# Eight weight loads of a transformer block: issued by GpSimd in pairs instead of by SyncE

## Chip, cores and metric

The kernel runs on all 8 cores of one Trainium2 chip. Each core works on one of the 8 sequences of the batch, with its own copy of the weights, and no core talks to another. The metric is device time in microseconds of the slowest core.

## What is computed

One block of a transformer for 512 tokens of 320 features per sequence: self-attention, cross-attention over a context of 512 x 192, and a gated feed-forward layer, each with a layer norm ahead and a residual behind.

```python
h1 = _ln(x, n1_g, n1_b)
x = _attn(h1, h1, q1, k1, v1, o1_w, o1_b, heads) + x          # 20 heads of 16
h2 = _ln(x, n2_g, n2_b)
x = _attn(h2, context, q2, k2, v2, o2_w, o2_b, heads) + x
h3 = _ln(x, n3_g, n3_b)
proj = h3 @ ff_w1 + ff_b1                                      # 320 -> 2 x 1280
a, g = jnp.split(proj, 2, axis=-1)
ff = a * jax.nn.gelu(g, approximate=False) @ ff_w2 + ff_b2     # 1280 -> 320
return ff + x
```

All is float32. The kernel splits each float32 operand into a rounded high part and a remainder ("hi" and "lo") and sums three products.

## The kernel before

**Stages.** After a start (loads, first norm, keys, queries, values) come 80 slots, `SLOTS = PHASES * H`: four phases of 20 heads. Phases 0 and 1 are self-attention on the first and the second half of the tokens, phases 2 and 3 cross-attention on the same halves. Then comes the feed-forward layer, first for one half, then for the other. In a slot TensorE makes the transposed scores of one head (line 560, two pairs of two matmuls), ScalarE the exponentials (line 812), and TensorE, some slots later, the outputs of a group of four heads (line 579). Seven slots ahead TensorE makes the same scores the other way (line 547, the "smax" step) and VectorE takes their maxima (line 993, into `nm`). Once a group is complete, TensorE transposes the maxima (line 592), ScalarE copies them (line 819) and SyncE puts them by DMA as a row into `qs` (`place_max`, line 1278). The scores of a group of four wait for that copy (line 556).

**Blocks between phases.** While phase p runs, what phase p - 1 left is finished: outputs scaled, projected, added (line 1032), normalized, transposed, made into features (`whole`, then `h`) and, in the first two blocks, into new queries. The tables `PE_AT`, `ACT_AT` and `DVE_AT` say at which half slot each step stands. GpSimd's share is written out by hand as a loop over q (lines 1239 to 1255): `outputs_by_dma`, `norm`, `normalize`, `features_lo` (line 1194), for q < 2 the stacking copies by DMA (line 313), `add_bias` (line 1204), and parts of the split of the feed-forward weights (`wa_part`, line 1237). After `features_lo` VectorE does the remainder of the last chunk of features (`feature_lo`, line 980), then goes on with maxima.

**The feed-forward weights.** `wa` (3 chunks of 128 rows x 2560) comes into `war` in six parts of 640 KB, `wb` (1280 x 320) into `wbr` in two parts of 800 KB. ScalarE rounds the parts of wa at the slots in `WA_AT` (line 842); the remainders of parts 0 to 2 are GpSimd's (line 1237), those of parts 3 to 5 VectorE's (line 1072, after slots 14, 15 and 19 of phase 3). The first feed-forward products (`pair_of`, from slot 77) wait for them. `wb` is rounded by ScalarE in the feed-forward stage (line 932).

**Who issues.** Every engine works through its own program in order. The eight loads are in SyncE's program: in the loop over slots, at the places in `WA_LOAD_AT` and `WB_LOAD_AT`. SyncE stands in that order between `place_max`, `store_outputs`, `gather` and `spread`, and each of these waits for another engine first. SyncE's transfers go by the hardware queue q1, those of GpSimd (so far only the stacking copies) by the software queue q0; both run on the same 16 DMA engines.

Of the kernel before, what the change touches and what calls it, by code (L numbers as in the profile page):

```python
# [26 lines left out]
H, DH = 20, 16  # L27
F = 4 * D
EPS = 1e-5
SCALE = DH ** -0.5  # L30
NT = N // P
HALF = N // 2
HT = HALF // P
DC, CC, MC = 3, 2, F // P
# [23 lines left out]
TILES = ["k2A", "k2B", "k2C", "qA", "kA", "qB", "kB", "qkC", "q0A", "q0B", "q0C", "q1A", "q1B", "q1C"]  # L58


WA_LOAD_AT = ((1, 7), (1, 16), (2, 19), (3, 0), (3, 4), (3, 6))
WA_AT = ((2, 6), (2, 9), (3, 6), (3, 7), (3, 11), (3, 13))
WEIGHTS_AT = (4, 9, 17)
WA_LO_AT = (14, 15, 19)
WB_LOAD_AT = (10, 19)

FF_FIRST_AT = ((SLOTS - 3, 1), (SLOTS - 2, 1), (SLOTS - 1, 1))

# [50 lines left out]
def build_program():  # L119
# [14 lines left out]
    wa_in = dram("wa", [P, DC, 2 * F])  # L134
    wb_in = dram("wb", [P, MC, D])
# [31 lines left out]
    war = ff_raw[1]  # L167
# [134 lines left out]
    def stack(queue, t, side, parts=(0, 1)):  # L302

        n = TILES.index(t)
        w = t[-1]
        heads, h0 = (4, 16) if w == "C" else (8, 8 * "AB".index(w))
        first = R64 if t == "qkC" and side else 0
        pairs = slice(h0 // 2, (h0 + heads) // 2)
        to = (ks2 if t[:2] == "k2" else ks1) if side else qs
        for part in parts:  # L310
            queue.wait_ge(*((sq_lo, n + 1) if part else (sq_hi, n + 1)))
            for term in [k for k, p in enumerate(K_PARTS if side else Q_PARTS) if p == part]:
                queue.dma_start(to[term:P:TERMS, pairs, tile_cols(t)].bitcast(F32),
                                sq_of(t, part).bitcast(F32)[first:first + DH * heads, :]).then_inc(
                                    stacked[t][1 if side else 2 if part else 0], 16)
# [850 lines left out]
    @block.gpsimd  # L1166
    def _(pool):
        def weight_lo(k):
            _, hi, lo, raw = SPLITS[k]
            pool.wait_ge(w_hi, k + 1)  # L1170
            nc.gpsimd.tensor_tensor(lo[:, :, :], raw[:, :, :], hi[:, :, :], ALU.subtract).then_inc(w_lo, 1)

        def norm(e):
            ts = slice(0, NT) if e == 0 else slice(HT * ((e - 1) % 2), HT * ((e - 1) % 2) + HT)
            pool.wait_ge(stats_ready, 2 * e + 2)
            nc.gpsimd.tensor_tensor(rstd[:, ts], vareps[:, ts], neghalf[:, ts], ALU.pow).then_inc(rstd_ready, 1)  # L1176
            pool.wait_ge(rstd_ready, e + 1)
            nc.gpsimd.tensor_tensor(nmr[:, ts], negmean[:, ts], rstd[:, ts], ALU.mult).then_inc(nmr_ready, 1)

        def normalize(e):  # L1180

            pool.wait_ge(nmr_ready, e + 1)
            if e:
                pool.wait_ge(t_ready, DC * e)
            T = HT * ((e - 1) % 2) + 1 if e else NT - 1
            for to, a in ((0, 0), (D, 2 * P)):
                nc.gpsimd.tensor_scalar(xn_of(e, T)[:, to:to + D - a], xs[:, T, a:D], rstd[:, T:T + 1],
                                        nmr[:, T:T + 1], ALU.mult, ALU.add).then_inc(xn_next_ready, 1)

        def features_lo(e):  # L1190

            for c in range(DC - 1):
                pool.wait_ge(h_hi, h_value(e, c))
                nc.gpsimd.tensor_tensor(h2[:, c, cols_of(e - 1)], whole_of(e, c), h1[:, c, cols_of(e - 1)],
                                        ALU.subtract).then_inc(h_lo_next, 1)

        def add_bias(e):

            tiles = range(NT) if e == 0 else range(HT * ((e - 1) % 2), HT * ((e - 1) % 2) + HT)
            pool.wait_ge(xn_ready, 2 * (NT - 1) + 2 * e)  # L1200
            pool.wait_ge(xn_next_ready, 2 + 2 * e)
            pool.wait_ge(bias_loaded[(e + 1) // 2], 16)
            for T in tiles:
                nc.gpsimd.tensor_tensor(xs[:, T, :], xs[:, T, :], bias[:, :],
                                        ALU.add).then_inc(bias_added, 1)

        def outputs_by_dma(q):

            pool.wait_ge(o_placed, 16 * (q + 1))
            pool.wait_ge(rs_placed, 16 * (q + 1))  # L1210
            nc.gpsimd.tensor_tensor(ot[:, :], ot[:, :], rsb[:, :], ALU.mult).then_inc(on_scaled, 1)
            pool.wait_ge(on_rounded[0], q + 1)
            nc.gpsimd.tensor_tensor(onl[:, 0, :], ot[:, :], onh[:, 0, :], ALU.subtract).then_inc(on_split[0], 1)  # L1213

        nc.gpsimd.memset(ident[:, :], 0.0).then_inc(ident_zero, 1)
        nc.gpsimd.memset(neghalf[:, :], -0.5).then_inc(ident_zero, 1)
        pool.wait_ge(ident_zero, 2)
        nc.gpsimd.affine_select(out=ident[:, :], in_=ident[:, :], compare_op=ALU.not_equal, fill=1.0, base=0,
                                pattern=[[-1, P]], channel_multiplier=1).then_inc(ident_ready, 1)
        nc.gpsimd.memset(ks1[:, :, :].bitcast(F32), 1.0).then_inc(ones_made[0], 1)  # L1220
        norm(0)
        normalize(0)
        for c in range(1, DC):
            pool.wait_ge(wqk_hi, c + 1)
            wqk_part(nc.gpsimd, c).then_inc(wqk_lo[1], 1)
        weight_lo(0)
        weight_lo(1)
        pool.wait_ge(ones_made[0], 1)
        stack(pool, "kA", 1)
        add_bias(0)  # L1230
        for k in (2, 3, 4):
            weight_lo(k)

        def wa_part(k):
            c, cols = k // 2, slice((k % 2) * F, (k % 2) * F + F)
            pool.wait_ge(wa_hi, k + 1)
            nc.gpsimd.tensor_tensor(wal[:, c, cols], war[:, c, cols], wah[:, c, cols], ALU.subtract).then_inc(wa_lo[0], 1)

        for q in range(PHASES):
            outputs_by_dma(q)  # L1240
            if q == 3:
                break
            norm(1 + q)
            normalize(1 + q)
            features_lo(1 + q)
            if q < 2:
                stack(pool, f"q{q}A", 0, (1,))
                stack(pool, f"q{q}B", 0)
                stack(pool, f"q{q}C", 0)
            add_bias(1 + q)  # L1250
            if q == 1:
                wa_part(0)
                wa_part(1)
            if q == 2:
                wa_part(2)

        def u_lo(r, f):
            k = MC * r + f
            pool.wait_ge(u1_ready, k + 1)
            nc.gpsimd.tensor_tensor(u2[:, f, :], u[:, k % 4, :], u1[:, f, :], ALU.subtract).then_inc(u2_ready, 1)  # L1260

        for f in range(MC):
            u_lo(0, f)
            if f == FF_AT["norm"]:
                norm(4)
                normalize(4)
        features_lo(4)
        add_bias(4)
        for f in range(MC):
            u_lo(1, f)  # L1270
# [3 lines left out]
    def _(sp):  # L1274
# [52 lines left out]
        for i in range(SLOTS):  # L1327
            p, l = i // H, i % H
            if maxima_group(i):
                place_max(maxima_group(i))  # L1330
            if p in (1, 2) and l == SP_AT["stack A"]:
                stack(sp, f"q{p - 1}A", 0, (0,))
            if l == SP_AT["gather"]:
                gather(p)
            if l == SP_AT["spread"]:
                spread(p)
            for G in range(max(0, i // GH - 2), i // GH):
                if GH * G + pv_at(G % NG)[NT - 1] // 2 + 1 == i and G % NG < STORED:
                    store_outputs(G)
            if p in (1, 3) and l == 0:  # L1340
                sp.wait_ge(bias_added, NT if p == 1 else 2 * NT)
                sp.dma_start(bias[:, :], bias_in[:, (p + 1) // 2, :]).then_inc(bias_loaded[(p + 1) // 2], 16)
            if (p, l) in WA_LOAD_AT:
                k = WA_LOAD_AT.index((p, l))
                if k == 0:

                    sp.wait_ge(v_evac, 2 * NT)
                if k == 2:

                    sp.wait_ge(tile_ready, len(TILES))  # L1350
                c, cols = k // 2, slice(k % 2 * F, k % 2 * F + F)
                sp.dma_start(war[:, c, cols], wa_in[:, c, cols]).then_inc(wa_loaded[k], 16)
            if p == 3 and l in WB_LOAD_AT:

                k = WB_LOAD_AT.index(l)
                fs = slice(k * MC // 2, (k + 1) * MC // 2)
                sp.wait_ge(st_ready, 2 * (3 * H + 8))
                sp.dma_start(wbr[:, fs, :], wb_in[:, fs, :]).then_inc(wb_loaded[k], 16)
        for T in range(NT):
            sp.wait_ge(y_ready, T + 1)  # L1360
            sp.dma_start(y_out[:, T, :], xs[:, T, :]).then_inc(y_stored, 16)
# [52 lines left out]
```

## Time and profile before

| | us |
|---|---|
| three runs | 287.06, 287.45, 297.33 |
| median | 287.45 |
| profiled execution, span of the slowest core (core 0) | 284.9 |
| spans of the other cores | 274.5 to 284.9 |
| TensorE busy | 253.3 (89%) |
| VectorE, ScalarE, GpSimd busy | 175.6, 163.9, 88.6 |

The profiled execution is known by its span alone; the runs' times also hold what lies around the span. In the rows PE is TensorE, DVE VectorE, ACT ScalarE, POOL GpSimd and SPq SyncE's queue. A row of the timeline has the start in us, the duration, engine, line, operation, what it writes and reads, how many were merged, and in brackets the idle time before it and what ended it. "PEclk" is the granted clock of TensorE as a share of full speed (2.4 GHz). The program is the same on all cores; their spans differ with the granted clock, whose mean is 0.928 on core 0 and 0.969 on core 2.

### The profile page before, as it was taken

How to read it: one execution, taken by the hardware profiler on the slowest of the kernel's cores; microseconds unless marked ns; L12 is line 12 of the kernel's file. 1: busy time of each engine (PE TensorE's matmuls, PEld its weight loads, DVE VectorE, ACT ScalarE, POOL GpSimd, SP SyncE). 2: the span in 40 equal slices, each digit the busy share in tenths (PEclk: the TensorE clock that was granted, in tenths of full speed). 3: DMA queues.
4: the chain of work that ended last, by engine and by line, in shares of the span. 5: the costliest groups of instructions: out<-in, count | busy, mean ns of one | idle time of the engine just before them, and what ended most of it. 6: DMA issues, size and time to landing. Idle time of an engine off the chain costs nothing.

```text
span 284.9 us, 6573 instructions; the slowest of 8 cores (274.5 to 284.9 us)
## 1 busy us (share of the span) xinstructions
PE 253.3 (89%) x1895; PEld 176.5 (62%) x1895; DVE 175.6 (62%) x330; ACT 163.9 (58%) x310; POOL 88.6 (31%) x103
## 2 busy tenths in 40 slices
PE   0179998999999998999999999898899699999995
PEld 0167775655546574544747444565447599999994
DVE  6874567878887962968597294979900337642121
ACT  8374225888876758537487743779753555323321
POOL 7547500302310254011035911105410135743232
PEclk9999998699999999978699995999658899999999
DMA  6999905000202125100003306334140000010001
GB/s 163 279 360 300 339 1 111 3 20 23 66 1 73 42 69 148 60 19 3 2 22 100 80 1 229 93 95 135 28 149 2 0 0 2 0 42 8 2 1 46
DMA packets 12697, 22.21 MB, mean 78 GB/s; under 512 B 3656, under 2 KB 7192, under 8 KB 12664
## 3 DMA queue, kind: packets, MB, share of 16 engines
q1 hardware_dynamic: 11848, 19.57, 22.1%
q0 software_dynamic: 816, 2.23, 2.4%
q8 instruction: 17, 0.28, 0.4%
q14 instruction: 16, 0.13, 0.2%
HBM read 12.08 MB, written 1.74 MB: 48 GB/s over the span
## 4 chain that ended last, share of the span: by engine, by line
PE 79%; DVE 7%; issue 6%; ACT 3%; DMA 3%; SPq 0%; POOL 0%; DVEq 0%; ACTq 0%; POOLq 0%
PE ps L321 24%; PE ps L547 16%; PE ps L579 16%; PE ps L560 9%; PE ps L737 6%; DVE nm L993 4%; DMA wk2r<-wk 3%; PE ps L592 3%; PE ps L518 2%; PE ps L496 1%; PE ps L600 1%; ACT pr L812 1%; PE ps L608 1%; DVE h L973 1%; DVE h L980 1%
## 5 line engine op out<-in xcount | busy, mean ns | idle before, releaser
L993 DVE TENSOR_REDUCE nm<-ps 128x1 f32<-128x512 f32 x160 | 102.6, 684 | 33.8 <-PE ps L547 32.7
L812 ACT ACTIVATE pr<-ps 128x512 f32<-128x512 f32 x160 | 89.0, 598 | 41.5 <-PE ps L560 38.4
L547 PE MATMUL ps<-ks,qs 63*128 63x512 f32 x160 | 69.6, 486 | 3.6 <-DVE nm L993 1.9
L560 PE MATMUL ps<-qs,ks 64*128 64x256 f32 x320 | 72.2, 337 | 0.1
L560 PEld LDWEIGHTS ps<-qs,ks 64*128 64x128 f32 x320 | 49.2, 205 | 10.9 <-issue 9.8
L579 PE MATMUL ps<-pr,v 128*17 128x256 f32 x640 | 52.7, 426 | 2.7 <-ACT pr L812 2.1
L547 PEld LDWEIGHTS ps<-ks,qs 63*128 63x128 f32 x160 | 29.1, 196 | 34.0 <-issue 33.6
L321 PE MATMUL ps<-h,wah 128*128 128x256 f32 x200 | 38.9, 290 | 0.0
L321 PEld LDWEIGHTS ps<-h,wah 128*128 128x128 f32 x200 | 31.8, 197 | 1.4 <-issue 1.3
L910 ACT ACTIVATE gate<-ps,small_sb 128x256 f32<-128x256 f32 x20 | 9.4, 474 | 29.7 <-PE ps L321 29.7
L321 PE MATMUL ps<-h,wal 128*128 128x256 f32 x120 | 26.1, 287 | 0.0
L1260 POOL TENSOR_TENSOR u<-u 128x256 fp32r<-128x256 f32 x20 | 17.9, 902 | 24.7 <-ACT u L918 24.7
L579 PEld LDWEIGHTS ps<-pr,v 128*17 128x17 f32 x640 | 13.2, 100 | 18.1 <-issue 9.5
L321 PEld LDWEIGHTS ps<-h,wal 128*128 128x128 f32 x120 | 20.8, 198 | 0.0
L737 PE MATMUL ps<-wbh,u 128*128 128x320 f32 x80 | 19.8, 312 | 0.2 <-POOL u L1260 0.2
L1120 DVE SCALAR_TENSOR_TENSOR u<-ps,small_sb,gate 128x256 f32<-128x256 f32 x10 | 4.8, 481 | 21.6 <-ACT gate L910 16.8
L1176 POOL TENSOR_TENSOR stat<-stat 128x2 f32<-128x2 f32 (+1 forms) x5 | 3.9, 781 | 43.5 <-DVE stat L960 43.5
L1159 DVE SCALAR_TENSOR_TENSOR u<-ps,small_sb,gate 128x256 f32<-128x256 f32 x10 | 4.8, 484 | 19.5 <-PE ps L321 19.5
L321 PE MATMUL ps<-c,wk2h 128*128 128x512 f32 x9 | 4.3, 495 | 13.0 <-DVE wk2l L1045 13.0
L737 PEld LDWEIGHTS ps<-wbh,u 128*128 128x128 f32 x80 | 13.9, 188 | 0.7 <-issue 0.7
L737 PE MATMUL ps<-wbl,u 128*128 128x320 f32 x40 | 12.4, 309 | 0.0
L1213 POOL TENSOR_TENSOR onl<-ot,onh 128x256 fp32r<-128x256 f32 x4 | 2.9, 727 | 30.1 <-ACT onh L836 30.1
(127 smaller groups left out, 345.2 us busy)
## 6 DMA issues: line engine op xcount, KB each, us to landing
war<-wa SPq DMA_DIRECT2D x6, 640.0 KB, 4.9
wbr<-wb SPq DMA_DIRECT2D x2, 800.0 KB, 4.7
outs<-onraw SPq DMA_DIRECT2D x8, 128.0 KB, 2.1
qs<-sq POOLq DMA_DIRECT2D x8, 128.0 KB, 2.7
wqk1r<-wqk SPq DMA_DIRECT2D x3, 320.0 KB, 9.8
qs<-sq SPq DMA_DIRECT2D x7, 128.0 KB, 2.3
ks<-sq_v SPq DMA_DIRECT2D x3, 256.0 KB, 4.8
ks<-sq_pr SPq DMA_DIRECT2D x3, 256.0 KB, 3.3
```

What stands on the lines that cost most here:

```text
L321: ins = nc.tensor.matmul(out, l, r, start=(n == 0), stop=(n == len(todo) - 1))
L518: ins = nc.tensor.transpose(features_in(e, c)[:, k * P:k * P + P], xn_of(e, T)[:, c * P:c * P + P], ident[:, :])
L547: nc.tensor.matmul(ps[:, turn_bank("smax", i, qt), :], qs[rows_of(h, STACK), h // 2, toks], keys_of(p)[0][rows_of(h, STACK), h // 2, :], s ...
L560: ins = nc.tensor.matmul(ps[:, scores_bank(i, pair), (kt % 2) * HALF:(kt % 2) * HALF + HALF], keys_of(p)[0][rows_of(h, ROWS), h // 2, kt * ...
L579: ins = nc.tensor.matmul(ps[32 * j:32 * j + DH + 1, OB, 0:HALF], v[:, kt, GH * g + j, :], pr_pairs[kt // 2][:, i % RINGS[kt // 2], kt % 2, :],
L592: ins = nc.tensor.transpose(ps[0:GH, turn_bank("maxima", G), qt * P:qt * P + P], nm[:, G % 2, qt, :], ident[:, :])
L737: ins = nc.tensor.matmul(ps[:, ACC[r] + t, 0:D], uu[:, f, toks], wt[:, f, :], start=(f == 0 and n == 0), stop=(f == MC - 1 and n == 2))
L812: nc.scalar.activation(pr_pairs[pair][:, i % ring, :, :].rearrange("p k n -> p (k n)"), ps[:, scores_bank(i, pair), :], ACT.Exp, scale=SCA ...
L910: nc.scalar.activation(gate[:, k % 2, :], ps[:, ff_bank(k, 1), 0:HALF], ACT.Gelu, bias=b1[:, MC + f:MC + f + 1]).then_inc(gate_ready, 1)
L993: nc.vector.tensor_reduce(nm[:, G % 2, qt, row:row + 1], ps[:, turn_bank("smax", i, qt), :], AX_X, ALU.max, negate=True).then_inc(smax_use ...
L1120: nc.vector.scalar_tensor_tensor(out=u[:, k % 4, :], in0=ps[:, ff_bank(k, 0), 0:HALF], scalar=b1[:, f:f + 1], in1=gate[:, k % 2, :], op0=A ...
L1260: nc.gpsimd.tensor_tensor(u2[:, f, :], u[:, k % 4, :], u1[:, f, :], ALU.subtract).then_inc(u2_ready, 1)
```

## The change

SyncE no longer issues the eight loads. GpSimd issues them in four pairs from its loop over q: parts 0 and 1 of wa in the first block, behind the stacking copies and ahead of `add_bias`; parts 2 and 3 at the same place of the second block; parts 4 and 5 behind `outputs_by_dma(2)`; both parts of wb behind `features_lo` of the third block and ahead of `add_bias`. The waits for the space that a load overwrites go along.

```diff
-WA_LOAD_AT = ((1, 7), (1, 16), (2, 19), (3, 0), (3, 4), (3, 6))
-WB_LOAD_AT = (10, 19)
@@ GpSimd
+        def wa_load(k):
+            if k == 0:
+                pool.wait_ge(v_evac, 2 * NT)
+            if k == 2:
+                pool.wait_ge(tile_ready, len(TILES))
+            c, cols = k // 2, slice(k % 2 * F, k % 2 * F + F)
+            pool.dma_start(war[:, c, cols], wa_in[:, c, cols]).then_inc(wa_loaded[k], 16)
+
+        def wb_load(k):
+            fs = slice(k * MC // 2, (k + 1) * MC // 2)
+            if k == 0:
+                pool.wait_ge(st_ready, 2 * (3 * H + 8))
+            pool.dma_start(wbr[:, fs, :], wb_in[:, fs, :]).then_inc(wb_loaded[k], 16)
+
         for q in range(PHASES):
             outputs_by_dma(q)
+            if q == 2:
+                wa_load(4)
+                wa_load(5)
             if q == 3:
                 break
             norm(1 + q)
...
                 stack(pool, f"q{q}C", 0)
+            if q == 0:
+                wa_load(0)
+                wa_load(1)
+            if q == 1:
+                wa_load(2)
+                wa_load(3)
+            if q == 2:
+                wb_load(0)
+                wb_load(1)
             add_bias(1 + q)
@@ SyncE, in the loop over slots
-            if (p, l) in WA_LOAD_AT:
-                k = WA_LOAD_AT.index((p, l))
-                if k == 0:
-
-                    sp.wait_ge(v_evac, 2 * NT)
-                if k == 2:
-
-                    sp.wait_ge(tile_ready, len(TILES))
-                c, cols = k // 2, slice(k % 2 * F, k % 2 * F + F)
-                sp.dma_start(war[:, c, cols], wa_in[:, c, cols]).then_inc(wa_loaded[k], 16)
-            if p == 3 and l in WB_LOAD_AT:
-
-                k = WB_LOAD_AT.index(l)
-                fs = slice(k * MC // 2, (k + 1) * MC // 2)
-                sp.wait_ge(st_ready, 2 * (3 * H + 8))
-                sp.dma_start(wbr[:, fs, :], wb_in[:, fs, :]).then_inc(wb_loaded[k], 16)
```

## Rows read from the trace of the kernel before

**Rows 1.** The page: granted clock in 40 slices of 7.12 us; shares of the chain.
```profile
PEclk9999998699999999978699995999658899999999
PE 79%; DVE 7%; issue 6%; ACT 3%; DMA 3%; SPq 0%; POOL 0%; DVEq 0%; ACTq 0%; POOLq 0%
```

**Rows 2.** TensorE's waits: for whom, us in total, times, longest; of eleven rows.
```profile
PE ps L321 <- DVE wk2l L1045: 13.0, 1, 13.0
...
PE ps L579 <- issue: 0.2, 1, 0.2
```

**Rows 3.** Tiles war and wbr: ns min/median/max, first and last start; one reader's timeline.
```profile
L1352 SPq DMA_DIRECT2D war<-wa x6: 352/398/450, 89.6 to 186.1; - x6
L842 ACT ACTIVATE wah<-war x6: 1261/1264/1273, 139.0 to 203.8; 128x1280 fp32r<-128x1280 f32 x6
...
DMA to landing us min/median/max: 4.1/4.9/5.5
L1358 SPq DMA_DIRECT2D wbr<-wb x2: 335/372/410, 195.2 to 206.7; - x2
L932 ACT ACTIVATE wbh<-wbr x2: 1529/1530/1531, 233.2 to 239.3; 128x1600 fp32r<-128x1600 f32 x2
...
198.87 1.27 ACT L842 ACTIVATE wah<-war 128x1280 fp32r<-128x1280 f32 x1
```

**Rows 4.** Line 313 on GpSimd: its own DMA issues, ns min/median/max.
```profile
L313 POOL DMA_DIRECT2D qs<-sq x14: 529/548/636, 104.7 to 157.0; - x14
```

**Rows 5.** Timeline of GpSimd, second and third block.
```profile
172.86 0.72 POOL L1211 TENSOR_TENSOR ot<-ot,rsb 128x256 f32<-128x256 f32 x1 [7.88 <-DMA rsb<-inverses]
...
191.75 0.72 POOL L1176 TENSOR_TENSOR stat<-stat 128x2 f32<-128x2 f32 x1 [11.49 <-DVE stat L960]
...
196.60 1.48 POOL L1194 TENSOR_TENSOR h<-whole,h 128x256 fp32r<-128x256 f32 x2 [2.50 <-DVE h L973]
198.04 1.87 POOL L1204 TENSOR_TENSOR xs<-xs,bias_sb 128x320 f32<-128x320 f32 x2
199.87 2.90 POOL L1237 TENSOR_TENSOR wal<-war,wah 128x1280 fp32r<-128x1280 f32 x1
```

**Rows 6.** Timeline of VectorE, second and third block.
```profile
150.51 0.42 DVE L980 TENSOR_TENSOR h<-whole,h 64x256 fp32r<-64x256 f32 x1
...
198.11 1.07 DVE L980 TENSOR_TENSOR h<-whole,h 64x256 fp32r<-64x256 f32 x1
...
201.73 2.39 DVE L1072 TENSOR_TENSOR wal<-war,wah 128x1280 fp32r<-128x1280 f32 x1
...
204.21 2.82 DVE L1072 TENSOR_TENSOR wal<-war,wah 128x1280 fp32r<-128x1280 f32 x2
```

**Rows 7.** Timeline of TensorE, third block; by stretch: length, busy, granted clock, DMA.
```profile
200.06 0.47 PE L547 MATMUL ps<-ks,qs 63*128 63x512 f32 x1 [1.12 <-DVE nm L993]
...
213.15 0.80 PE L321 MATMUL ps<-h,wah 128*128 128x256 f32 x2
199.00:201.00 2.00, 0.94 (x11) 1.00 0.23 68
```

**Rows 8.** Core 2: TensorE and VectorE in the same part of the program.
```profile
194.71 0.47 PE L547 MATMUL ps<-ks,qs 63*128 63x512 f32 x1 [1.12 <-DVE nm L993]
...
203.64 0.50 PE L321 MATMUL ps<-h,wah 128*128 128x256 f32 x2
198.87 2.82 DVE L1072 TENSOR_TENSOR wal<-war,wah 128x1280 fp32r<-128x1280 f32 x2
```

**Rows 9.** Timelines of SyncE, TensorE and VectorE: small copies and who uses them.
```profile
109.00 0.57 SPq L1278 DMA_DIRECT2D qs<-rows  x1
110.98 0.73 PE L560 MATMUL ps<-qs,ks 64*128 64x256 f32 x6
...
154.06 0.63 SPq L1287 DMA_DIRECT2D sums<-onraw  x1
156.65 0.25 DVE L1002 RECIPROCAL inv<-sums 128x16 f32<-128x16 f32 x1 [0.17 <-DMA sums<-onraw]
```

## Prediction

> **What bounds the kernel now.** I read the page first. In its chain of work TensorE holds 79% of the span, VectorE 7% and DMA 3%, and that 3% is the load of wk2 at the very start [rows 1]. So late DMA shows nowhere after the start-up. The second view is TensorE's list of waits: the first of its eleven entries belongs to the start, the last is 0.2 us in all, and none names a DMA [rows 2]. No load of a feed-forward weight is waited for. The third view is the rows of the moved loads and their readers: the six parts of wa are issued from 89.6 to 186.1 us and rounded by ScalarE from 139.0 to 203.8; wb is issued at 195.2 and 206.7 and read from 233.2 [rows 3]. The loads are early by tens of us, or by about ten at the end.
>
> One more thing sets the time. The granted clock falls to its lower level (1.2 GHz, shown as 0.50) in four stretches of this core, around slices 7, 17 to 19, 24 and 28 to 31 of the page [rows 1]. I come back to the last.
>
> **Taken from SyncE.** Eight issues: six of about 0.40 us and two of about 0.37 [rows 3], so 6 x 0.40 + 2 x 0.37 = 3.1 us. SyncE spends its time waiting for results of other engines, and no engine waits for a SyncE issue in [rows 2], so I count 0. From below: had TensorE waited for a copy of maxima queued behind a load, a DMA entry would stand there; so the gain is at most that last entry, 0.2 us.
>
> **Given to GpSimd.** It already issues copies of its own; fourteen took 0.53 to 0.64 us each [rows 4]. A pair then costs 2 x 0.55 = 1.1 us of GpSimd. The bounds: a pair as cheap as SyncE's, 0.8 us; at the dearest row, 2 x 0.64 = 1.3. There are four places.
> - After the stacking copies in the first and second block, ahead of add_bias. What is behind it on GpSimd is add_bias and (second block) two wal parts, and then GpSimd is idle for 7.88 us until rsb lands [rows 5]; the first block has no wal parts there and a longer idle. 1.1 us disappears in it.
> - After outputs_by_dma of the third block: GpSimd is idle from there for 11.49 us until stat comes at 191.75, so from 180.3 [rows 5]. Hidden.
> - After features_lo of the third block, ahead of add_bias and the wal part (lines 1204, 1237). This one changes something.
> The new waits cost nothing: v_evac is long reached, all tiles are done once the stacking copies have been issued, and the count of st_ready belongs to the scores before slot 68, while features_lo of that block runs at slot 70.
>
> **The one gain.** At 196.60 GpSimd does features_lo (1.48 us), and directly behind it, at 198.04, add_bias for 1.87 [rows 5]. VectorE's subtraction at line 980 starts at 198.11, beside add_bias, and takes 1.07 us. The same instruction one block earlier, where GpSimd has stacking copies ahead and is idle, takes 0.42 [rows 6]. So the collision costs 1.07 - 0.42 = 0.65 us, and TensorE's line 547 stands behind it: its 1.12 us wait, ended by VectorE's nm, is at 200.06 [rows 7]. After the change the two issues lie at about 198.1 to 199.2, and when add_bias starts, line 980 has been over since 198.11 + 0.42 = 198.53. The 1.12 us wait becomes 0.47, and the next slots move by 0.65, since TensorE here follows VectorE. The bounds: if the issues themselves hold VectorE as add_bias does, line 980 lasts up to 0.42 + 1.1 = 1.52, a loss of 0.45; if not, a gain of 0.65. No row shows a VectorE instruction with two SBUF inputs beside a GpSimd issue. I take the gain, because the issue reads no tensor and GpSimd's arithmetic is what ran beside both slow rows.
>
> The Trainium skill (SBUF — State Buffer, section "SBUF: two separate sides") has a VectorE instruction with two SBUF inputs wait for a GpSimd instruction that reads SBUF, and its summary adds that one which only writes is no hindrance. By that the sum is the -0.65, as an issue writes descriptors only; by the same page's sentence that either of the two engines holds the ports for a whole instruction, an issue that did count would make it the +0.45.
>
> **What moves late behind it.** Add_bias and the wal part of GpSimd start 1.1 us later, at 199.2 and about 201.0. VectorE's own three wal parts (line 1072) then start at 201.73 - 0.65 = 201.08, and the first collides with GpSimd's part as it does now (2.39 us; the last two take 1.41 each) [rows 6]. If all four go one after another, that is 201.0 + 2.90 + 3 x 1.41 = 208.1, against 204.21 + 2.82 = 207.03 now. Even if VectorE held the issues up until its last wal part is over, GpSimd's would end at 207.03 + 1.87 + 2.90 = 211.8. All are wanted by the first feed-forward matmul at 213.15 [rows 7], or 212.5 after the shift. 4 us are left, so it costs nothing on this core. On core 2, where the clock stays up there, the same matmul is at 203.64 and VectorE's parts end at 198.87 + 2.82 = 201.69 [rows 8]. By the same sum (its third block is 200.06 - 194.71 = 5.35 us earlier) they would end at 208.1 - 5.35 = 202.8, and the matmul would be wanted at 203.0: just hidden.
>
> **The transfers.** One load of 640 KB lands 4.9 us after issue in the middle of [rows 3]; a pair back to back takes at most 9.8. The latest is the third pair, issued at 180.3 and landed by about 190; its parts are wanted at 198.9 and 203.8. The wb pair, from 198.1, lands by about 208 and is read at 233.2. All arrive in time: 0. Beside them run SyncE's small copies, the maxima above all. One is issued at 109.00, and TensorE wants it in slot 36, at the end of the group of six scores that starts at 110.98 and takes 0.73 [rows 9], some 2.5 us later; the same recurs at slots 56 and 76. Another small copy, sums, issued at 154.06 while GpSimd's stacking copies are in flight, released VectorE at 156.65: 2.6 us under load [rows 9]. The stacking copies load the engines at slot 36 and 56 already now, and TensorE shows no wait there, so I take 0; the price when that fails is a rival below.
>
> **Sum.** 0 (SyncE) + 0 (GpSimd) - 0.65 (line 980) + 0 (wal) + 0 (transfers) = -0.65 us. The profiled execution spans 284.9 us; 284.25 after. Its own time outside the span isn't given; the median of the three runs, 287.45, is 2.55 above it, so the forecast is 284.25 + 2.55 = 286.8 us. Own range, with 0.3 us of the 0.39 by which the two lowest runs differ to either side: 286.5 to 287.1.
>
> **Rivals.**
> - *The clock stays up in the last block.* In 199 to 201 us TensorE is busy 0.94 of 2.00, the emptiest stretch near, and then the clock falls (slices 28 to 30 of the page) [rows 1, 7]. Core 2, with the same 1.12 us wait, kept its upper level: from that wait to the first feed-forward matmul it took 203.64 - 194.71 = 8.93 us, core 0 took 213.15 - 200.06 = 13.09 [rows 7, 8]. With 0.65 us less idle the fall might not come on the slowest core: 4.2 us more, so 286.8 - 4.2 = 282.6. Against: 0.47 us of the hole stay, core 2 had the whole hole and no fall, so that it alone doesn't decide, and one core without its fall leaves seven others. Chance 0.15.
> - *Maxima held back (the other side).* If a maxima copy has to wait for the whole pair that GpSimd put in front, issued at about the same time, it lands after 9.8 us and is wanted after 2.5: TensorE stops for 7.3 us at slot 36, and as long at slot 56, +14.6 in all: 286.8 + 14.6 = 301.4. It decides once a copy lands later than those 2.5 us. For it: SyncE's order put these loads behind the maxima and GpSimd's doesn't. Against: the 2.6 us under load [rows 9], which is hardly more than 2.5. Chance 0.06. The mild form, one us each at slots 36, 56 and 76, gives 286.8 + 3.0 = 289.8; chance 0.10. By the Trainium skill (DMA: Bandwidth & Descriptors, section "Queues, rings and completion order") an engine turns from one queue to the next after each packet, so that a copy would wait for a packet and not for the pair; no row shows a load of this size in GpSimd's queue.
> - *The issue holds line 980 itself.* The +0.45 above: 287.45 + 0.45 = 287.9. For it: it is the same engine in the same place; against: it reads no tensor. Chance 0.10.
>
> **How the numbers follow.** Forecast 0.56, clock 0.15, maxima whole 0.06, mild 0.10, issue holds line 980 0.10, other 0.03. The range reaches from the clock case less the 0.39 of scatter, 282.2, to the mild form, 289.8, and leaves out about 0.1. Two per cent (5.7 us), about what can be told from no change here, is 281.7 and 293.2. Faster by that needs the clock case and another 0.9 us besides: 0.08. Slower: the whole-maxima case and part of the rest, 0.07. The likeliest case is "within" with or without its gain. Within: 0.85.
>
> **What would show it.** Line 980 of the third block at 0.42 us, the 1.12 us wait of line 547 down to about 0.5 on every core; GpSimd's issues at 0.55 us; wah and wbh never ended by a DMA; no wait of TensorE on line 560 at slots 36, 56, 76. I am wrong if line 980 stays near 1.07, if the issues last several us, or if the clock falls in other places than now on the slowest core, which outweighs everything counted here.

## The result and the profile after

| | us |
|---|---|
| before, median beside it | 287.61 |
| after, median of four runs (297.31 to 300.36) | 298.78 |
| after / before | 1.0404, 95% interval 1.0267 to 1.0542 |
| profiled execution after, span of the slowest core (core 3; core 3 before: 284.0) | 295.6 |

The change costs 11.2 us where I forecast 0.65 us less; 298.78 lies outside the range of 282.2 to 289.8. Here and below a median takes all runs of a kernel, while a ratio takes the fast ones only (it leaves out runs in which one die's cores ran at a lower clock than the other's or that were over 1.5% above the fastest), so it can differ from the quotient of two medians.

In the changed kernel the lines that stay have numbers lower by 2 on TensorE, ScalarE and VectorE: line 558 is 560 of before, 545 is 547, 978 is 980, 991 is 993. `place_max` issues at line 1302, GpSimd's loads at 1243 (wa) and 1249 (wb).

The page of after: granted clock in 40 slices of 7.39 us, the chain's shares, the group of line 558 (busy, mean ns, idle time before and who ended most of it), and the moved loads (KB each, median us to landing).

```profile
PEclk9999997599999998557799997799955799999999
...
PE 75%; DMA 7%; DVE 6%; issue 6%; ACT 4%; POOL 0%; ACTq 0%; DVEq 0%; SPq 0%; POOLq 0%
...
L558 PE MATMUL ps<-qs,ks 64*128 64x256 f32 x320 | 76.2, 348 | 6.0 <-DMA qs<-rows 5.3
...
war<-wa POOLq DMA_DIRECT2D x6, 640.0 KB, 5.7
wbr<-wb POOLq DMA_DIRECT2D x2, 800.0 KB, 6.7
```

DMA was 3% of the chain and is 7%; 3% are a load at the start, as before, and 3% are `qs<-rows`, the copy of the maxima. The granted clock is at 5, 5, 7, 7 in slices 16 to 19 (118 to 148 us), where before had 9, 7, 8, 6 on core 0 [rows 1]. TensorE's waits say for what (us in total, times, longest):

```profile
PE ps L558 <- DMA qs<-rows: 5.3, 2, 3.7
...
PE ps L545 <- DVE nm L991: 1.0, 3, 0.5
```

The first row didn't exist before [rows 2]: TensorE waits for the maxima that SyncE copies into `qs`. The second is the predicted gain: this wait was up to 1.12 us [rows 7]. Both can be followed in the timelines of core 3: GpSimd, SyncE, TensorE.

```profile
106.16 3.83 POOL L311 DMA_DIRECT2D qs<-sq  x7 [3.17 <-ACT sq L781]
109.98 1.12 POOL L1243 DMA_DIRECT2D war<-wa  x2
111.12 1.71 POOL L1202 TENSOR_TENSOR xs<-xs,bias_sb 128x320 f32<-128x320 f32 x2
...
166.70 1.13 POOL L1243 DMA_DIRECT2D war<-wa  x2
...
207.56 1.16 POOL L1249 DMA_DIRECT2D wbr<-wb  x2
...
210.39 2.90 POOL L1235 TENSOR_TENSOR wal<-war,wah 128x1280 fp32r<-128x1280 f32 x1
```
```profile
110.46 0.56 SPq L1302 DMA_DIRECT2D qs<-rows  x1
...
130.14 0.54 SPq L1302 DMA_DIRECT2D qs<-rows  x1
...
166.73 0.56 SPq L1302 DMA_DIRECT2D qs<-rows  x1
```
```profile
112.43 0.73 PE L558 MATMUL ps<-qs,ks 64*128 64x256 f32 x4
116.84 0.76 PE L558 MATMUL ps<-qs,ks 64*128 64x256 f32 x2 [3.67 <-DMA qs<-rows]
...
208.94 0.47 PE L545 MATMUL ps<-ks,qs 63*128 63x512 f32 x1 [0.48 <-DVE nm L991]
...
216.15 0.76 PE L558 MATMUL ps<-qs,ks 64*128 64x256 f32 x2 [1.60 <-DMA qs<-rows]
```

The first pair is issued at 109.98, the maxima for slot 36 at 110.46, half a us behind it. TensorE is ready for them at 116.84 - 3.67 = 113.17, which is 2.7 us after the issue. The chain of waits has the copy itself:

```profile
110.46 6.14 DMA qs<-rows
116.60 0.24 issue
116.84 0.76 PE ps L558 x2
```

4 KB landed after 6.14 us. The DMA view of core 3 over 105 to 120 us (40 slices of 0.375 us: share of the 16 engines, GB/s; then issues with their median us to landing) shows what it shared the engines with:

```profile
DMA  0003768889977666000056898799999654100000
GB/s 0 0 0 109 240 224 295 279 219 325 309 262 251 153 186 153 0 0 0 0 96 177 287 341 218 300 396 369 374 402 372 201 148 156 41 0 0 0 0 0
...
war<-wa POOLq DMA_DIRECT2D x2, 640.0 KB, 6.5
...
inverses<-inv SPq DMA_DIRECT2D x1, 8.0 KB, 6.7
```

Between 111.0 and 112.5 us nothing moves, though the pair is issued; from 112.5 the engines are busy, mostly at 7 tenths and more, and the copy lands at 116.60, when that share falls. On the eight cores the copy took 4.5 to 6.1 us. The 8 KB of inverses behind it took 6.7 us too.

**Where the time went.** SyncE's copy for slot 36 and the next one are marks in both kernels. Core 3 of before, SyncE's timeline:

```profile
109.25 0.57 SPq L1278 DMA_DIRECT2D qs<-rows  x1
...
120.99 0.53 SPq L1278 DMA_DIRECT2D qs<-rows  x1
```

Before, 120.99 - 109.25 = 11.74 us; after, 130.14 - 110.46 = 19.68: 7.94 us more. The wait is 3.67 of them. The other 4.27 lie in the granted clock of the stretch behind the wait. The rows of stretches show it (length, busy time of TensorE, its weight loads, VectorE, ScalarE and GpSimd, granted clock, DMA share, GB/s), first between the two marks, before and after:

```profile
109.25:120.99 11.74, 10.65 (x93) 5.65 (x85) 6.68 (x12) 7.76 (x15) 1.24 (x2) 1.00 0.26 79
```
```profile
110.46:130.14 19.68, 16.00 (x94) 7.65 (x86) 6.94 (x12) 7.96 (x15) 2.35 (x4) 0.66 0.24 79
```

For nearly the same matmuls TensorE is busy 5.35 us longer (16.00 - 10.65), while its idle time grows by only 2.59, from 1.09 to 3.68: before, it stood still for 1.09 us here for other reasons. So 4.27 is the least that the clock costs. The same rows for 115 to 135 us, before and after:

```profile
115.00:135.00 20.00, 18.77 (x116) 9.80 (x115) 15.47 (x31) 9.88 (x21) 1.46 (x2) 0.83 0.03 9
```
```profile
115.00:135.00 20.00, 18.16 (x81) 9.12 (x82) 10.02 (x18) 6.02 (x11) 0.73 (x1) 0.54 0.14 49
```

0.54 is nearly all at the lower level (1.2 GHz), and TensorE gets 81 matmuls through instead of 116. In this execution all eight cores have the wait at slot 36 (2.0 to 3.7 us) and 0.50 to 0.57 in these 20 us; before, no core waits there and none is under 0.83. Of the 11.6 us by which core 3's span grew, 1.21 lie ahead of slot 36 (110.46 - 109.25) and 7.94 here. The remaining 2.45 come later; 1.60 of them may be the wait at slot 76.

VectorE in the third block:

```profile
207.65 0.42 DVE L978 TENSOR_TENSOR h<-whole,h 64x256 fp32r<-64x256 f32 x1
...
210.62 4.02 DVE L1070 TENSOR_TENSOR wal<-war,wah 128x1280 fp32r<-128x1280 f32 x1
...
214.73 2.82 DVE L1070 TENSOR_TENSOR wal<-war,wah 128x1280 fp32r<-128x1280 f32 x2
```

The instruction that took 1.07 us beside add_bias [rows 6] takes 0.42, on every core. The wal parts end at 217.55.

### The profile page after: what moved, and what is told of

Read it like the earlier page. It is cut to its first block, busy times and chain, and to the rows that moved or that the text cites. A ratio compares the mean times of both kernels' runs of the same rounds, so it can differ in the third digit from the quotient of the medians.

```text
span 295.6 us, 6572 instructions; the slowest of 8 cores (283.0 to 295.6 us)
## 1 busy us (share of the span) xinstructions
PE 260.9 (88%) x1895; PEld 179.9 (61%) x1895; DVE 176.9 (60%) x330; ACT 164.3 (56%) x310; POOL 93.4 (32%) x111
## 4 chain that ended last, share of the span: by engine, by line
PE 75%; DMA 7%; DVE 6%; issue 6%; ACT 4%; POOL 0%; ACTq 0%; DVEq 0%; SPq 0%; POOLq 0%
PE ps L319 21%; PE ps L545 17%; PE ps L577 15%; PE ps L558 9%; PE ps L735 6%; DMA qs<-rows 3%; DMA craw<-ctx_t 3%; PE ps L590 2%; DVE nm L991 2%; PE ps L516 2%; DMA ks<-sq_v 1%; PE ps L598 1%; PE ps L494 1%; ACT pr L810 1%; PE ps L606 1%
## 5 line engine op out<-in xcount | busy, mean ns | idle before, releaser
L558 PE MATMUL ps<-qs,ks 64*128 64x256 f32 x320 | 76.2, 348 | 6.0 <-DMA qs<-rows 5.3
L545 PE MATMUL ps<-ks,qs 63*128 63x512 f32 x160 | 73.4, 516 | 2.6 <-DVE nm L991 1.0
L558 PEld LDWEIGHTS ps<-qs,ks 64*128 64x128 f32 x320 | 52.5, 215 | 17.2 <-issue 15.8
L577 PE MATMUL ps<-pr,v 128*17 128x256 f32 x640 | 55.1, 443 | 0.9 <-ACT pr L810 0.4
L545 PEld LDWEIGHTS ps<-ks,qs 63*128 63x128 f32 x160 | 30.9, 211 | 34.3 <-issue 33.9
L1209 POOL TENSOR_TENSOR ot<-ot,rsb 128x256 f32<-128x256 f32 x4 | 2.9, 727 | 35.0 <-DMA rsb<-inverses 35.0
```

Source lines behind the costliest of these rows:

```text
L545: nc.tensor.matmul(ps[:, turn_bank("smax", i, qt), :], qs[rows_of(h, STACK), h // 2, toks], keys_of(p)[0][rows_of(h, STACK), h // 2, :], s ...
L558: ins = nc.tensor.matmul(ps[:, scores_bank(i, pair), (kt % 2) * HALF:(kt % 2) * HALF + HALF], keys_of(p)[0][rows_of(h, ROWS), h // 2, kt * ...
L577: ins = nc.tensor.matmul(ps[32 * j:32 * j + DH + 1, OB, 0:HALF], v[:, kt, GH * g + j, :], pr_pairs[kt // 2][:, i % RINGS[kt // 2], kt % 2, :],
```

## Experiments

Theory: the first pair is put on the DMA engines just ahead of the maxima for slot 36, the copy lands behind it, TensorE waits, and the clock falls. Rivals: GpSimd as issuer (its software queue), the traffic as such wherever it lies, the other pairs, or the clock alone. Unless said otherwise an experiment starts from the kernel before, and none leaves out any work. "Wait" is TensorE's for the maxima, "clock" the granted one over 115 to 135 us, both by core of the profiled execution.

| | before beside it, median us | median us | ratio, 95% interval | wait at slot 36 | clock |
|---|---|---|---|---|---|
| first pair alone | 287.31 | 296.15 | 1.0309, 1.0214 to 1.0404 | 2.0 to 3.4 (cores 4 to 7) | 0.50 to 0.54 (cores 4 to 7) |
| second pair alone | 287.31 | 286.75 | none | none | 0.89 to 1.00 |
| wb pair alone | 287.31 | 289.69 | 1.0060, 0.9962 to 1.0157 | none | 0.83 to 1.00 |
| SyncE issues the first pair ahead | 287.31 | 298.53 | 1.0380, 1.0272 to 1.0489 | 2.5 to 4.2 | 0.50 to 0.57 |
| no load moved, maxima late | 288.58 | 297.19 | 1.0346, 1.0198 to 1.0495 | 3.4 to 3.7 | 0.50 to 0.54 |
| all pairs behind the maxima | 288.58 | 286.75 | 0.9961, 0.9918 to 1.0004 | none | 0.83 to 1.00 |
| first pair behind add_bias | 288.58 | 288.31 | 0.9984, 0.9909 to 1.0058 | none | 0.83 to 1.00 |
| one part in the first place | 288.58 | 296.98 | 1.0298, 0.9984 to 1.0612 | none to 2.8 | 0.50 to 0.97 |

**1. One pair at a time.** In each, one pair moves to GpSimd and SyncE keeps the other loads.

```diff
...
+            if q == 0:          # second kernel: q == 1, parts 2 and 3; third: q == 2, wb
+                wa_load(0)
+                wa_load(1)
             add_bias(1 + q)
```

> Only parts 0 and 1 of wa are issued by GpSimd, in the first block; the other six loads stay with SyncE at their old places. Late-maxima theory: the pair stands in the DMA engines just ahead of the maxima for slot 36, whose copy lands about 6 us after its issue, TensorE waits 2 to 3.7 us for it on all or nearly all cores, the clock stays at 0.50 from about 118 to 135 us, and nearly the whole loss is here: 294 to 298 us. Third-block theory (the loss comes from what moved around the wb pair and the wal parts): no wait for qs<-rows, about 287.5 us.

> Only parts 2 and 3 of wa are issued by GpSimd, in the second block. Late-maxima theory: a wait at slot 56 of 0 to 1.9 us, by how the pair and the copy meet, and a small loss or none, 287 to 291 us. If every pair on GpSimd costs the same, a loss of a third to a half of the whole, 291 to 293 us.

> Only the two parts of wb are issued by GpSimd, in the third block. Late-maxima theory: the subtraction of the last feature chunk takes 0.42 us instead of 1.07, line 547 waits 0.48 instead of 1.12, the maxima for slot 76 come up to 1.6 us late where the clock is at its upper level: 286 to 289 us. Third-block theory: most of the loss is here, 294 to 298 us.

The first pair alone costs 296.15 - 287.31 = 8.8 us, with the wait at slot 36 and the low clock behind it. The wb pair makes some cores wait 0.9 to 2.1 us at slot 76 and its ratio can't be told from 1. The second pair makes three cores wait at slot 56, 0.8, 1.8 and 0.9 us. Its median is 0.6 below that of before beside it (287.31), but its five runs reach from 285.92 to 292.23 and gave no interval; see experiment 7.

**2. The same order, SyncE as issuer.** SyncE issues parts 0 and 1 right ahead of the maxima for slot 36; GpSimd issues no load.

```diff
+            if (p, l) == (1, 13):
+                sp.wait_ge(mt_ready, maxima_group(i) + 1)
+                for k in (0, 1):
+                    ...
+                    sp.dma_start(war[:, c, cols], wa_in[:, c, cols]).then_inc(wa_loaded[k], 16)
             if maxima_group(i):
                 place_max(maxima_group(i))
...
```

> GpSimd issues nothing new. SyncE issues parts 0 and 1 of wa itself, right ahead of the maxima for slot 36 (in its slot 33); the rest is as before. If what counts is a large pair ahead of the copy in the DMA engines, whichever queue it is in: the copy lands 6 us or more after its issue (behind the pair in the same queue, up to 9.8), TensorE waits 3.5 to 7 us, and the time is 294 to 300 us. If it is GpSimd's own queue that holds SyncE's copies up: a wait below 1 us and 287 to 289 us.

The loss is there again, 1.0380. I had expected a wait of 3.5 to 7 us; it was 2.5 to 4.2. SyncE's timeline and the chain of core 5, one of the two slowest:

```profile
111.13 0.83 SPq L1334 DMA_DIRECT2D war<-wa  x2
112.07 0.57 SPq L1278 DMA_DIRECT2D qs<-rows  x1
```
```profile
112.07 5.52 DMA qs<-rows
```

So neither GpSimd as issuer nor its queue is needed. The Trainium skill (DMA: Bandwidth & Descriptors, section "Issuing engines are not separate DMA queues") says that transfers started by different engines end up on the same 16 engines and interleave there. These runs agree in that the issuer makes no difference to the copy: behind the pair it took 4.5 to 6.1 us on the eight cores with GpSimd as issuer and 4.5 to 6.2 with SyncE.

**3. Late maxima without a load.** No load moves. SyncE waits for two small copies of its own, which nothing reads, and then issues the maxima.

```diff
...
+            if (p, l) == (1, 13):
+                sp.wait_ge(mt_evac, maxima_group(i) + 1)
+                for k in range(2):
+                    sp.dma_start(idle_out, small_in[:, 0:2 * NT]).then_inc(idle_done, 16)
+                    sp.wait_ge(idle_done, 16 * (k + 1))
```

> No load is moved: all eight stay with SyncE at their old places. SyncE only waits out two small DRAM-to-DRAM copies, about 2 us each, before it issues the maxima for slot 36, so that this one copy lands some 4 us late while the DMA engines carry nothing extra. If TensorE's wait for the maxima and the fall of the clock behind it are the loss: a wait of 2.5 to 4 us at slot 36, the clock at 0.50 for most of 115 to 135 us, 294 to 298 us. If the traffic of the loads costs something of its own besides the wait: only the wait itself is lost, 290 to 291 us.

The chain of the slowest core:

```profile
111.06 2.16 DMA idle<-small
...
113.29 2.10 DMA idle<-small
...
115.52 1.70 DMA qs<-rows
...
117.45 0.76 PE ps L562 x2
```

With nothing ahead of it the maxima copy takes 1.70 us, but it starts 4.5 us late, and that alone gives 1.0346, every core at 0.50 to 0.54. So late maxima suffice, without any load beside them.

**4. The pairs moved, the order kept.** Two kernels. The first is the changed one with all eight loads on GpSimd, the first, second and wb pair only once a maxima copy has landed, and add_bias of the third block waits for line 980. In the second only the first pair moves, behind add_bias.

```diff
...
             add_bias(1 + q)
+            if q < 2:
+                pool.wait_ge(max_placed[1 - q], 16 * (5 + 3 * q))
+                wa_load(2 * q)
+                wa_load(2 * q + 1)
...
```
```diff
...
             add_bias(1 + q)
+            if q == 0:
+                wa_load(0)
+                wa_load(1)
```

> GpSimd issues all eight loads as in the change, but the first, second and last pair only once the maxima copy of slot 33, 53 and 73 has landed (a wait on that copy's semaphore), behind add_bias and, in the third block, behind the wal part; add_bias of the third block waits for the subtraction of the last feature chunk. Late-maxima theory: no wait of TensorE for qs<-rows, the subtraction takes 0.42 us, 286 to 288 us. If GpSimd's queue itself slows SyncE's copies or loads on GpSimd cost otherwise: 291 us or more.

> As the run with the first pair alone on GpSimd, but the pair stands behind add_bias instead of ahead of it, so it is issued some 1.7 us later and about 1.2 us after the maxima copy instead of 0.5 us before it. Late-maxima theory: the copy's own pieces are ahead of the pair then, the wait falls to 0 to 1 us, 286 to 289 us. If any pair near the copy holds it up, whatever the order: a wait of 1.5 us or more and 292 to 296 us.

Neither shows a loss. In the second the timelines of SyncE and GpSimd on core 3 have the order turned round:

```profile
108.75 0.56 SPq L1295 DMA_DIRECT2D qs<-rows  x1
```
```profile
109.95 1.13 POOL L1245 DMA_DIRECT2D war<-wa  x2
```

The pair is issued 1.20 us behind the maxima, where the change has it 0.48 ahead. These 1.7 us decide, and pairs of loads that come behind the maxima do no harm that shows. The first of the two, with the predicted gain in it, has the lowest ratio of all, but its interval still reaches 1.0004.

**5. Half the traffic.** Only part 0 at the first place.

```diff
...
+            if q == 0:
+                wa_load(0)
             add_bias(1 + q)
```

> Only part 0 of wa is issued by GpSimd at the first place, ahead of add_bias; part 1 and the rest stay with SyncE. Late-maxima theory with a delay that grows with what stands ahead of the copy: 640 KB instead of 1280 KB, the copy lands about 4 us after issue instead of 6, a wait of 0.5 to 1.5 us, and 288 to 292 us, by whether the clock falls behind so short a wait. If the first 640 KB already make the whole delay: 2 to 3.7 us of wait and 294 to 298 us.

The copy in the chain of core 3:

```profile
110.59 4.35 DMA qs<-rows
```

On the seven cores that wait for it the copy takes 3.8 to 5.3 us, so 640 KB ahead of it still held it. Waits are 1.3 to 1.9 us on six cores, 2.8 on one and none on another. The clock is at 0.50 to 0.57 on five cores and at 0.91 to 0.97 on the other three, two of which waited 1.5 us. The slowest core is one where it fell, which may be why the median is nearly that of the whole pair. I had expected a wait of 0.5 to 1.5 us and 288 to 292 us, so the theory did worse here than its rival; the interval just reaches 1.

**6. Length and place of the wait.** The kernel of experiment 3 with one small copy instead of two, and the same kernel with its two copies ahead of the maxima for slot 56.

```diff
-                for k in range(2):
+                for k in range(1):
```
```diff
-            if (p, l) == (1, 13):
+            if (p, l) == (2, 13):
```

> No load moves. SyncE waits for one small copy of its own to land before it issues the maxima for slot 36; with two such copies (2.16 and 2.10 us) TensorE waited 3.5 us there, and the time was 1.0346 of before. With one, TensorE's wait should be about 3.5 - 2.1 = 1.4 us. Theory (the clock is the larger part of the loss, and falls after a wait long enough): as with one part of wa in front, waits of 1.3 to 1.5 us let the clock fall on some cores and not on others, so the slowest core loses most of the 9 us: 292 to 297. Rival (the loss follows the length of the wait): 1.4/3.5 of the loss of 10, so about 4 us, 291 to 292. Rival (below some length nothing falls): the wait alone, 1.4 us, 289.

> No load moves. SyncE waits for two small copies of its own to land before it issues the maxima for slot 56, twenty slots after the place where the same two copies cost 10 us. TensorE should wait about 3.5 us at slot 56. Theory (what counts is the length of the wait, not the place): the clock falls to 0.50 behind slot 56 as it did behind slot 36, and the time is 295 to 298. Rival (slot 36 is a place of its own, and slot 56 takes such a wait): only the wait, about 3.5 us, 291, with the clock behind slot 56 as in the kernel before.

With one copy the median was 293.53 beside 286.59 before. All cores wait 1.3 to 1.6 us; on five the clock then fell (0.50 to 0.57 over 115 to 125 us), on three it didn't (0.85 to 1.00). That splits wait from clock inside one execution. SyncE's timeline on core 0 (wait 1.3, fell) and on core 2 (wait 1.4, stayed):

```profile
111.66 0.57 SPq L1280 DMA_DIRECT2D qs<-rows  x1
...
126.74 0.55 SPq L1280 DMA_DIRECT2D qs<-rows  x1
```
```profile
112.03 0.56 SPq L1280 DMA_DIRECT2D qs<-rows  x1
...
122.72 0.54 SPq L1280 DMA_DIRECT2D qs<-rows  x1
```

15.08 against 10.69 us between the same two marks, at 0.52 and 0.97 over 115 to 135 us: with nearly the same wait the clock costs 4.4 us, about the 4.27 left over in the result.

At slot 56 the two late copies cost as much as at slot 36: 296.92 beside 286.59 (neither kernel gave an interval). Core 0, TensorE's wait and the stretch behind it:

```profile
PE ps L562 <- DMA qs<-rows: 3.6, 1, 3.6
```
```profile
161.00:181.00 20.00, 19.54 (x90) 9.44 (x94) 10.99 (x20) 6.55 (x12) 2.20 (x2) 0.50 0.24 69
```

Every core has 0.50 to 0.54 there, against 0.83 to 1.00 before. So slot 36 is no place of its own.

**7. The changed kernel, mended step by step.** First its first pair alone is put behind add_bias, then the second pair too. The third and the wb pair stay where the change has them.

```diff
-            if q == 0:
-                wa_load(0)
-                wa_load(1)
             ...
             add_bias(1 + q)
+            if q == 0:          # second kernel: q < 2, parts 2 * q and 2 * q + 1
+                wa_load(0)
+                wa_load(1)
```

> The changed kernel with one edit: GpSimd issues the first pair behind add_bias of the first block, some 1.7 us later; the other three pairs stay where the change put them. Theory (the first pair ahead of the maxima for slot 36 is the whole measurable loss; second and wb pair cost waits of 0 to 2 us on some cores that the slowest core doesn't show): no wait of TensorE at slot 36, clock of 0.83 to 1.00 over 115 to 135 us, and a time within 0.5% of before, about 287 to 289 against 287.5. Rival (the first pair alone cost 8.9 of the 11.2 us, so the second and the wb pair cost the other 2.3): about 290, with waits at slots 56 and 76 and a lower clock behind slot 56 on most cores.

> The changed kernel with its first and its second pair behind add_bias of their blocks, some 1.7 us later; the third and the wb pair stay where the change put them. With the first pair alone put behind, the time was 292.96 against 287.11: no wait at slot 36, waits of 0.5 to 1.5 us on five cores at slot 56, and a clock of 0.50 to 0.57 behind slot 56 on three. Theory (those 5.8 us are the second pair's, put 0.03 us ahead of the maxima for slot 56): no wait at slots 36 and 56, clock of 0.83 to 1.00 over 115 to 135 and 161 to 181 us, and a time within 0.7% of before, 286 to 289. Rival (they are the wb pair's, whose waits at slot 76 stay, or those of GpSimd's loads as such): again about 293.

The first of them went against my theory. I had it within 0.5% of before; its median is 292.96 (six runs, 290.77 to 294.61) beside 287.11, without an interval. Slot 36 is mended on every core: no wait, clock 0.83 to 1.00. But the second pair is issued 0.03 us ahead of the maxima for slot 56, and five cores wait there, 0.5 to 1.5 us. On cores 0, 3 and 4 the clock is at 0.50 to 0.57 over 161 to 181 us, and core 3 is the slowest. TensorE's timeline on core 0 and the stretch behind it:

```profile
160.12 0.47 PE L558 MATMUL ps<-qs,ks 64*128 64x256 f32 x2 [1.41 <-DMA qs<-rows]
```
```profile
160.00:170.00 10.00, 9.88 (x50) 5.12 (x54) 4.99 (x10) 3.02 (x6) 4.52 (x2) 0.54 0.32 109
```

With the second pair behind add_bias too the loss is gone: 286.89 beside 287.23, ratio 0.9970, interval 0.9916 to 1.0024. So the second pair is a second, smaller case of the same thing, and the wb pair costs nothing that shows, though with it still ahead of the maxima for slot 76 five cores wait there, 1.4 to 3.1 us. Three of these (waits of 1.4 and twice 2.0) keep a clock of 1.00 over 205 to 220 us. In the profile of the second pair alone (experiment 1) the clock fell on one core only (0.53, after 1.8 us of waiting), whose span of 283.8 us was no longer than another's 284.2. But two of that kernel's five runs, 291.71 and 292.23, lie at the level of this one, with spans of 282 us or more on six and seven cores (two to four in the other three, five to seven here). They have no profile, so why it fell on more cores here, and whether it did in those two, isn't settled. Nor is it always the wait that comes last: core 4's 1.16 us at that place end with ScalarE, and core 5 waited 1.5 us for the copy and kept its clock.

**8. The gain by itself.** No load moves; add_bias of the third block waits until VectorE has done line 980.

```diff
             if q < 2:
                 stack(pool, f"q{q}C", 0)
+            if q == 2:
+                pool.wait_ge(h_lo, DC + 3)
             add_bias(1 + q)
```

> The kernel before with one added wait: GpSimd's add_bias of the third block waits until VectorE has done line 980. No load moves. Line 980 there took 1.07 us in the kernel before and 0.42 once GpSimd was kept away from it. Theory (the gain of the prediction is real, and the loss lies in the transfers alone): line 980 at 0.42 us, line 547's wait from 1.12 to about 0.5, and no new wait of TensorE on the maxima; 0.65 us less, so 286.8 against 287.45. Rival (the clock of the last block decides the slowest core): if the shorter hole keeps the clock up there, some 4 us less, about 283. Rival on the other side: add_bias and GpSimd's wal part come 0.65 us later and hold VectorE's wal parts; then no change.

287.39 beside 286.59, ratio 1.0059, interval 0.9987 to 1.0131. Line 980 takes 0.42 us on all eight cores and TensorE's line 547 waits 0.5 at the longest: the 0.65 us are there in the steps and don't come out in the time. Two cores had 0.60 and 0.54 over 199 to 215 us and spans of 285.8 and 284.1; the other six, at 0.98 to 1.00, spans of 274.8 to 278.4. The slowest core is one whose clock falls in the last block, and such a core there was with the wait shortened too.

## Why the prediction was wrong

- **SyncE's issues, 0: not contradicted.** No experiment priced them by themselves. All pairs on GpSimd behind the maxima gives a ratio that can't be told from 1.
- **GpSimd's issues, 1.1 us a pair, hidden: right.** 1.11 to 1.16 us at all four places, in time in which GpSimd was idle later.
- **The one gain, -0.65 us: right as a step, invisible in the sum.** Line 980 went from 1.07 to 0.42 us, the wait behind it from 1.12 to 0.48. The issues don't hold VectorE, so that rival (287.9) falls. In experiment 8 the time of the slowest core doesn't show it.
- **The wal parts, hidden: right, though one was mis-sized.** I let them go one after another from 201.0 to 208.1, 7.1 us; they run from 210.39 to 217.55, 7.16 us. VectorE's first part shows 4.02 us, as if it waited for GpSimd's: that ends at 210.39 + 2.90 = 213.29, and one of 1.42 us (half of the 2.82 of the last two, nearly) behind it would end at 214.7, where this one does. The first feed-forward matmul is at 221.24, so 3.7 us are left, where I had counted some 4.
- **"The transfers": 0. This step failed.** I put it at nothing because one small copy, sums, had landed 2.6 us after its issue "under load" [rows 9] and TensorE showed no wait. That load was stacking copies of 128 KB and less, which landed in 2.1 to 2.5 us there; the pair is 1,280 KB and was put ahead of the copy, and no row of before had that. The rows that I did have gave reason to doubt it: one load lands 4.9 us after issue [rows 3], and the copy was wanted after 2.5 us [rows 9]. Measured: wanted after 2.7, landed after 6.14.
- **The rival "maxima held back": the right mechanism, chance 0.06, sizes off.** "It decides once a copy lands later than those 2.5 us" held. I let the copy wait for two loads one after another, 9.8 us, so 7.3 us of TensorE at slot 36 and as many at slot 56. It lands with the pair's end, but the two run side by side and land after 6.5 us in the middle, so the wait is 3.67 at slot 36; on core 3 there was none at slot 56 and 1.60 at slot 76. What I left out is the clock behind the wait, at least 4.27 us, more than the wait itself. The two errors nearly cancel, by luck: 301.4 against 298.78. The mild form, one us each, had no clock in it either; with 1.3 to 1.6 us at one place the time was already 293.53.
- **The rule on turns.** In the prediction I took from the Trainium skill (DMA: Bandwidth & Descriptors, section "Queues, rings and completion order") that an engine turns between queues after each packet, so that the copy would wait for a packet and not for the pair. By that it should land little later than the 1.70 us of experiment 3. It took 4.5 to 6.1, and 3.8 to 5.3 behind one part: the measurement decides. What holds it for so long isn't shown by these views.
- **The rival "clock stays up"** (282.6): not seen; the slowest core still has 0.52 over 215 to 230 us, where the last block now lies.

## What to carry to other kernels

For every small transfer that something waits for, compare two numbers of the trace: when it is wanted after its issue, and when the last large transfer issued ahead of it or together with it lands. A large load belongs behind the small copy, whichever engine issues it: 1.7 us of order were worth 9 us here, and where the loads came behind the copies, moving them to another engine changed nothing measurable. And price a new wait of TensorE with the clock behind it: here 3.7 us of waiting brought at least 4.3 us more.

## What was not expected of the hardware

- A wait of TensorE of 2.0 to 3.7 us at slot 36 was followed by 20 us at a granted clock of 0.50 to 0.57 on all eight cores of the profiled execution. That isn't certain even in the changed kernel: in another of its runs core 1 had a mean clock of 0.988 and a span of 273.6 us, with no profile to say whether it waited. After waits of 1.3 to 1.6 us it fell on five of eight cores in one execution, and where it did, the next stretch took 15.08 instead of 10.69 us (cores 0 and 2). At slot 76 two cores waited 2.0 us and kept it, so the length of a wait alone doesn't tell.
- A 4 KB copy landed after 4.5 to 6.1 us behind 1,280 KB from another queue, 4.5 to 6.2 behind the same from its own queue, 3.8 to 5.3 behind 640 KB, and 1.70 alone.
- On core 3, after GpSimd's issue at 109.98, no DMA engine moved anything from 111.0 to 112.5, so the copy issued half a us later met the whole pair.
